# A gated selective scan and a ternary FFN on eight cores: the z tiles of the first token chunk stay on chip, and the weight casts are issued earlier

### What does this kernel compute?

```python
# per sequence: L = 2048, D = 1024, E = 2048, N = 16 states, FFN inner 4096
x1   = layernorm(x)
xz   = x1 @ W_in.T                       # (L, 2E)
xs, z = split(xz)                        # xs, z: (L, E)
B, C = xs @ W_B.T, xs @ W_C.T            # (L, N)
dt   = softplus(xs @ W_dt.T + b_dt)      # (L, E)
A    = -exp(A_log)
h_t  = exp(min(dt_t * A, 20)) * h_(t-1) + dt_t * B_t * xs_t     # (E, N) for each t
y    = sum_n(h * C) + xs * D
y    = y * silu(z)                       # the gate
x    = x + (y @ W_out.T) * sigmoid(output_gate)
# FFN with quantised activations and ternary weights:
x2   = layernorm(x)
x    = x + bit(silu(bit(x2, w_gate)) * bit(x2, w_up), w_down)
```

### Which lines change?

Four things are changed.

- The silu of a z tile of chunk 0 is written by ScalarE straight into `szb`, in the half that the gate of that tile reads. Before tile c it waits until gate c-2 has freed that half. The 16 stores and 16 loads of chunk 0's z tiles are gone.
- GpSimd's gate in chunk 0 waits for ScalarE's eviction instead of a load.
- The two halves of `szev` now serve the z tiles of chunks 1 to 3 alone.
- The casts of dt weights are put 10 slots earlier in GpSimd's list, those of z weights 14 slots earlier.

```diff
-ZNUM = {k: n for n, k in enumerate(q[0] for _, q in PARTS if q[0][0] == "z")}
+ZNUM = {k: n for n, k in enumerate(q[0] for _, q in PARTS
+                                   if q[0][0] == "z" and q[0][1] > 0)}
...
     if _key[0] == "z":
-        put("sp", _t + 3, "zstore", _key)
+        if _key[1] > 0:
+            put("sp", _t + 3, "zstore", _key)
...
-    put("sp", max(_k * N + 8, EVICT["z", _k // EC, _k % EC][1] + 5), "zload", _k)
-    assert EVICT["z", _k // EC, _k % EC][1] + 5 < _k * N + N + 2
+    if _k >= EC:
+        put("sp", max(_k * N + 8, EVICT["z", _k // EC, _k % EC][1] + 5), "zload", _k)
+        assert EVICT["z", _k // EC, _k % EC][1] + 5 < _k * N + N + 2
+    else:
+        assert (_k - 1) * N + 3 < EVICT["z", 0, _k][1] < _k * N + N + 3
...
-         + sorted([(16 * c - 56, "dt", c) for c in range(2, EC)]
-                  + [(16 * c - 30, "z", c) for c in range(1, EC)]
+         + sorted([(16 * c - 66, "dt", c) for c in range(2, EC)]
+                  + [(16 * c - 44, "z", c) for c in range(1, EC)]
                   + [(144 + 12 * j, "o", j) for j in range(8)]))
...
                     gp.wait_ge(s_yev, k + 1)
-                    gp.wait_ge(s_szl[k % 2], 16 * (k // 2 + 1))
+                    if k < EC:
+                        gp.wait_ge(s_actev, ACT_ORD["z", 0, k])
+                    else:
+                        gp.wait_ge(s_szl[k % 2], 16 * ((k - EC) // 2 + 1))
...
             elif key[0] == "z":
+                if key[1] == 0:
+                    c = key[2]
+                    if c >= 2:
+                        sc.wait_ge(s_yb, c - 1)
+                    sc.activation(blk(szb, c % 2), src[:, :], ACTF.Silu
+                                  ).then_inc(s_actev, 1)
+                    return
                 n = ZNUM[key]
```

### Where does the old version spend its time?

One profiled execution on the slowest core, in us unless ns is written; L12 is line 12 of the kernel. 1 busy time (PEld: TensorE's weight loads), 2 busy tenths in 40 slices (PEclk: granted clock), 3 DMA queues, 4 the chain that ended last, 5 costly groups with the idle time before them and its releaser, 6 DMA issues.

```text
span 2373.1 us, 34862 instructions; the slowest of 8 cores (2334.7 to 2373.1 us)
## 1 busy us (share of the span) xinstructions
PE 1905.9 (80%) x9270; PEld 906.3 (38%) x9270; DVE 1878.7 (79%) x2048; ACT 1541.0 (65%) x2545; POOL 1325.6 (56%) x1143
## 2 busy tenths in 40 slices
PE   6696675665678688679899988888887989887998
PEld 2352232222234343234344444444443444443444
DVE  2877897888897578799888989987889999885451
ACT  2678987686667888687346687885445767442550
POOL 1566776675655455456667566666666666671000
PEclk9797877676799899889899999999998999998999
DMA  9758989978788655975955536446564373755443
GB/s 162 208 139 234 254 212 236 239 197 249 232 278 273 186 183 186 221 229 177 249 192 172 176 111 162 143 131 163 187 220 131 109 181 120 179 179 181 149 137 125
DMA packets 297485, 444.42 MB, mean 187 GB/s; under 512 B 157520, under 2 KB 201936, under 8 KB 297296
## 3 DMA queue, kind: packets, MB, share of 16 engines
q1 hardware_dynamic: 290240, 421.09, 59.7%
q0 software_dynamic: 7056, 21.11, 5.8%
HBM read 378.68 MB, written 82.44 MB: 194 GB/s over the span
## 4 chain that ended last, share of the span: by engine, by line
PE 43%; DVE 19%; ACT 11%; issue 10%; DMA 9%; DVEq 4%; SPq 3%; POOL 1%; ACTq 0%; POOLq 0%
DVE H_t L1419 12%; PE ps L1576 10%; PE ps L1602 6%; PE ps L1520 5%; PE u_ps L1628 5%; PE ps L1503 4%; PE y_ps L1613 4%; ACT a_t L1060 4%; PE ps L1588 3%; PE u_ps L1576 2%; DMA pf<-w_u 2%; DMA sz_s<-szev 2%; ACT L1195 2%; DMA wq_s<-p8a 1%; ACT pf L1156 1%
## 5 line engine op out<-in xcount | busy, mean ns | idle before, releaser
L1021 POOL TENSOR_TENSOR hc<-H_t,Cb 128x512 bf16<-128x512 f32 x1024 | 1225.2, 1202 | 768.4 <-DVE H_t L1419 738.9
L1419 DVE TENSOR_TENSOR_SCAN H_t<-a_t,h_state,u_ps 128x512 f32<-128x512 f32 x1024 | 1253.6, 1263 | 110.4 <-PE u_ps L1628 73.8
L1060 ACT ACTIVATE a_t<-dtb,A_all 128x512 f32<-128x512 bf16 x1024 | 680.3, 713 | 164.7 <-DVE H_t L1419 164.4
L1628 PE MATMUL u_ps<-diag,wT 128*128 128x256 bf16 x2048 | 341.7, 294 | 246.6 <-DVE H_t L1419 246.0
L1576 PE MATMUL ps<-wF,xqF 128*128 128x512 fp8e4 x1736 | 432.8, 398 | 65.5 <-ACT gu L1128 39.8
L1613 PE MATMUL y_ps<-hc,ident 128*128 128x512 bf16 x1024 | 332.0, 408 | 68.3 <-POOL hc L1021 62.4
L1628 PEld LDWEIGHTS u_ps<-diag,wT 128*128 128x128 bf16 x2048 | 201.4, 103 | 444.4 <-issue 344.9
L1576 PEld LDWEIGHTS ps<-wF,xqF 128*128 128x128 bf16 x1736 | 172.7, 101 | 271.0 <-issue 106.9
L1503 PE MATMUL ps<-xs,wF 128*128 128x512 bf16 x1024 | 256.7, 397 | 6.0 <-ACT szev L1122 5.0
L1054 ACT COPY h_state<-H_t 128x2 f32<-128x2 f32 x384 | 72.0, 188 | 251.8 <-DVE H_t L1419 250.0
L1602 PE MATMUL ps<-wF,q2F 128*128 128x512 fp8e4 x768 | 186.0, 391 | 0.2 <-issue 0.2
(11 more groups left out here) (145 smaller groups left out, 1735.1 us busy)
## 6 DMA issues: line engine op xcount, KB each, us to landing
wF<-wq_s SPq DMA_DIRECT2D x192, 512.0 KB, 4.1
pf<-w_g SPq DMA_DIRECT2D x64, 512.0 KB, 8.3
pf<-w_u SPq DMA_DIRECT2D x64, 512.0 KB, 8.1
wF<-wout_s SPq DMA_DIRECT2D x64, 512.0 KB, 5.1
wF<-wdt_s SPq DMA_DIRECT2D x62, 512.0 KB, 4.9
wI<-win_s SPq DMA_DIRECT2D x81, 256.0 KB, 5.0
pf<-w_d SPq DMA_DIRECT2D x32, 512.0 KB, 4.9
xt<-x SPq DMA_DIRECT2D x28, 512.0 KB, 5.7
```

The lines of the kernel that those rows point to most:

```text
L1021: gp.tensor_tensor(blk(hc, t % RC), blk(H_t, t % RH), blk(Cb, t % N), ALU.mult).then_inc(s_hc, 1)
L1060: sc.activation(blk(a_t, tau % RA), blk(dtb, k % 3), ACTF.Exp, scale=A_all[:, tau % SL:tau % SL + 1]).then_inc(s_exp, 1)
L1419: ve.tensor_tensor_scan(blk(H_t, tau % RH), blk(a_t, tau % RA), u_tile(tau), h_state[:, at:at + 1], ALU.mult, ALU.add).then_inc(s_scan, 1)
L1628: m = te.matmul(u_ps[:, at:at + 256], blk(wT[k % 3], b, 128), diag[:, dg:dg + 256], start=True, stop=True)
```

### How long did it take before?

| what | value |
|---|---|
| time, median of 3 runs | 2357.45 us (2353.43 to 2358.86) |
| profiled execution: its own time, span of its slowest core | 2375.0 us, 2373.1 us |
| spans of the eight cores in it | 2334.7 to 2373.1 us |
| TensorE, VectorE, ScalarE, GpSimd busy | 80%, 79%, 65%, 56% |
| DMA bytes, mean rate | 444.42 MB, 187 GB/s |
| z tiles to DRAM and back | 64 stores and 64 loads of 128 KB |
| casts of dt weights: number, median to landing | 14, 10.4 us |
| casts of z weights: number, median to landing | 16, 8.8 us |
| ScalarE idle before silu of z, waiting for a store of z, 100 to 560 us | 17.0 us in 4 waits |

### Did it help?

Change in run time: -0.43%.

With the change the kernel takes 2353.77 us, median of 22 runs (2342.0 to 2508.68), against 2359.85 us for the kernel before (22 runs, 2353.43 to 2513.39). Medians and ranges include runs in which one die's clock fell; the comparison is of the undisturbed runs alone: ratio 0.9957, 95% interval 0.9940 to 0.9975. The kernel is 0.43% faster, about 10 us (6 to 14), not 29 us.

A forecast was written before the change was run, and what follows sets the result against it. The prediction took chunk 0 to be held up mostly by SyncE's in-order queue. Z stores, 34 us, and casts of dt weights, 24 us, made 58 us; half, 29 us, was counted, giving 2328 us, range 2297 to 2350 us.

The forecast's parts named there:

- half of the DMA pieces on the chain of waits come back: Chunk 0, 100 to 560 us: of 58 us of z stores and casts on the chain, half, 29 us, is won.
- The sum: Chunk 0's chain of waits: z stores 34 us plus casts of dt weights 24 us, together 58 us, counted half.
- The idle time of the busiest engine, 55 us of 400: From 200 to 600 us even the busiest engine waits 55 us, mostly for SyncE's in-order queue.
- Casts issued 10 to 14 slots earlier (18 to 25 us) are ready when they are needed: Chunk 0: the lead exceeds the 9 to 10 us a cast takes to land, so SyncE's cast waits shrink to little.
- Both parts count: Chunk 0: z stores hold 34 us and casts of dt weights 24 us of the chain, before halving.
- ScalarE at 94 us in 100 can't go much faster: Chunk 0, 200 to 300 us: ScalarE is nearly full, a reason to count only half of 58 us.
- The rival, DMA throughput bounds the first token chunk: Chunk 0: nothing is won there and earlier casts delay the start, giving 2363 us; no separate chance stated.
- The other half of the rival: Start-up: casts moved there delay the first loads by about 1.5 MB of traffic, 6 us; no separate chance stated.
- Transfers issued sooner queue longer: Chunk 0: at a DMA share of 0.9 earlier transfers queue longer; only 4 of some 108 MB leave.
- Later chunks keep the gain: After chunk 0: later chunks do the same work, so they should keep the 29 us.

### Why was the prediction wrong?

**Result.** 29 us less were forecast, 2328 us with a range of 2297 to 2350 us; the kernel became 0.43% faster, about 10 us. The direction was right, the size three times too large.

**Main cause.** The first token chunk takes as long as VectorE's own work in it, 413 us before and after, plus VectorE's waits, and the waits that the change removes lay mostly on queues and engines that run ahead of VectorE. On SyncE's queue 175 us of waits for casts and z stores shrank to 2 us, and on ScalarE 23.5 us of waits for stores (12.9 us for z tiles, 10.6 us for ternary weights) went to zero; VectorE's waits in the same stretch fell by 9.9 us, from 73.5 to 63.6 us, and the chunk by 10.0 us, from 489.9 to 479.9 us (means of eight cores). ScalarE, relieved, waited 9 us longer for VectorE's scans; SyncE's queue waited 180 us longer for engines.

**Where the 10 us were won.** Some 6 us of them are one stall: ScalarE waited 4.6 to 6.6 us for a store of z, until some time from 188 to 198 us, was late with a decay tile by that, and VectorE stood still for the tile 4.8 to 6.9 us on every core. With z tiles direct alone, as with the whole change, this stall was at most 0.3 us, with early casts alone 1.9 to 8.3 us. Between 309 and 492 us two more stretches of 32 scans each got 3.6 us shorter, as VectorE's waits there for loads of x (3.3 us), for TensorE's results ahead of scans (3.6 us) and for FFN weights (1.4 us) went; the stretch between them got 2.1 us longer, and the first 32 scans 1.7 us.

**The step that failed: half of the DMA pieces on the chain of waits come back.** The sum took z stores, 34 us, and casts, 24 us, from the chain over 100 to 560 us and counted half of the 58 us. The chain says who released whom last, not how much earlier everything would have been without that release; other waits took the place of those pieces. After the change the chain showed scans, 21.9% instead of 13.9%, and FFN weight loads, 11.7% instead of 4.9%. What could be won through ScalarE and the loads was readable on VectorE, before the change: 13.6 us for the decay tiles of ScalarE and 7.7 us for loads, 21 us in all, of which 9.5 us came back. In the Trainium skill, "Perfetto Trace Analysis", "Optimization Strategy", stands to find the gaps on the engine that is being optimised and what blocks them; this trace agrees, as VectorE's gaps fell by 9.9 us and the chunk by 10.0 us, while the waits of SyncE's queue rose by 15 us.

**The idle time of the busiest engine, 55 us of 400, was said to be mostly waiting for SyncE's queue.** This was wrong in the same way. 29.9 of VectorE's 73.5 us were waits for TensorE's results, which the change doesn't touch (28.3 us after), and 11.2 us were waits for the last ScalarE pass before each of two weight means (14.3 us after). Even with two thirds of the FFN load traffic of the chunk and 51 us of ScalarE's work taken out together, 43.7 us of VectorE's waits stayed, 28.9 us of them for TensorE, and the chunk was 21.4 us shorter than with the change alone. What TensorE's part costs was not tried: no run made its results come earlier.

**Casts issued 10 to 14 slots earlier (18 to 25 us) are ready when they are needed.** Right: the queue's waits for them fell from 128 us to 2 us, mean of the cores.

**Both parts count.** The sum gave z tiles 34 and casts 24 us before halving. With z tiles direct alone the cores' spans averaged 2340.5 us, with early casts alone 2340.3 us, before 2344.3 us: about 4 us each. The timed ratios, 0.9990 (0.9964 to 1.0016) and 0.9979 (0.9958 to 1.0001), don't exclude zero for either. The single profile of each shows a chunk of 480.0 and 481.9 us, almost the whole gain from each part. The stall of 6 us at 191 to 201 us goes with the z tiles, and from 309 to 367 us, where loads of x were late, each part alone gives 3 to 4 us. What each is worth in the sum stays open, as with z tiles direct alone a later stretch of 32 scans, from about 357 us on, took 66.6 us instead of 61.1.

**ScalarE at 94 us in 100 can't go much faster, and so limits the gain from 200 to 300 us.** The limit was read off the wrong engine. With its 64 passes of absolute values cut from 1044 to 240 ns each, 51 us less work, the chunk was 8.6 us shorter, and ScalarE stood waiting for scans 81 us instead of 48. With VectorE's 32 rounding passes cut by 15.4 us in all it was 10.5 us shorter. So a microsecond of work returned 0.68 us on VectorE and 0.17 us on ScalarE, by one profile each; by the timed ratios 12 us came back of VectorE's 15.4 and 6 us of ScalarE's 51, the latter within the noise. ScalarE's passes lie from 177 to 406 us and VectorE's behind them, so that VectorE's own work sets the pace is shown for the last part of the chunk, and argued for the rest.

**The rival, DMA throughput bounds the first token chunk, so that nothing is won there.** It doesn't. With the FFN weight loads cut to a quarter of their columns, 34 MB less traffic in the chunk (DMA share 0.52 instead of 0.96 from 200 to 300 us) the chunk was 10.2 us shorter. The other half of the rival, a start-up made longer by earlier casts, hardly shows: the first scan starts at 73.9 us, before at 73.6 us, and the first 32 scans take 58.5 us, before 56.8 us.

**Transfers issued sooner queue longer.** Right: FFN weight loads of 512 KB from 100 to 560 us took 12.1 us to landing in the median (slowest core) after, 9.6 us before. The 108 MB that the prediction gave for the traffic of this stretch were too many: the trace of the kernel before has 99.1 MB. No term of the sum hangs on it.

**Later chunks keep the gain.** Right in these two profiles: from the first scan of the second chunk to the end 1787.1 us, before 1786.3 us.

### What carries over to other kernels?

Choose the engine whose work is a fixed list through the stretch and is nearly full, here VectorE, and add up its own waits by releaser; a change that leaves its work alone is worth what falls in that sum, here 9.9 us of 73.5. Waits of an issue queue and DMA pieces on the chain are not amounts to be won: 183 us of the first and 58 us of the second were worth 10 us. The highest busy share doesn't name the pacing engine either: ScalarE, at 92 us in 100 from 200 to 300 us, gave back about a sixth of what was taken from it, VectorE later in the chunk about two thirds.

### What did the runs show that was not expected?

A VectorE pass can be many times longer than its size. The rounding pass on 64 columns, slowest core of that run, 420 to 539 us (min/median/max in ns):

```profile
L1419 DVE TENSOR_SCALAR pf<-pf,cols x30: 223/254/2846, 421.2 to 534.9; 128x64 f32<-128x64 f32 x30
```

The same pass on 1024 columns, kernel after:

```profile
L1418 DVE TENSOR_SCALAR pf<-pf,cols x31: 722/753/3219, 421.2 to 548.3; 128x1024 f32<-128x1024 f32 x31
```

Sixteen times fewer columns take 0.5 us off the median, and the mean of 504 ns is twice the median of 254: some passes hardly shrink. The timeline of the run with short passes shows one of them, issued while GpSimd multiplies:

```profile
462.55 3.38 POOL L1026 TENSOR_TENSOR hc<-H_t,Cb 128x512 bf16<-128x512 f32 x3
...
463.82 1.05 DVE L1419 TENSOR_SCALAR pf<-pf,cols 128x64 f32<-128x64 f32 x1
```

It took 1.05 us and began 1.27 us into three GpSimd multiplications of 1.13 us each. All 256 short passes of the eight cores fit one pattern: each of the 40 that took over 300 ns ended within 90 ns after the end of a GpSimd instruction, and each of the 64 with no GpSimd instruction beside it took 221 to 255 ns. The trace shows this coincidence; no run moved one engine's work away from the other's to try it. In the Trainium skill, "SBUF — State Buffer", "SBUF: two separate sides", a VectorE operation in a two-port mode and a GpSimd operation exclude each other from a shared pair of ports for a whole instruction; the long passes in this trace, up to 2846 ns where three GpSimd instructions end in turn, fit that, and no run of this case isolates it.
